# The causal mask of the row scores: added by VectorE together with the maximum, instead of by TensorE matmuls

### Which function is being tuned?

```python
w = jnp.einsum('bhqd,bhkd->bhqk', q, k) * inv
causal = jnp.tril(jnp.ones((S, S), jnp.float32))[None, None]
w = w * causal + NEG * (1.0 - causal)
w = jax.nn.softmax(w, axis=-1)
a_self = _merge_heads(jnp.einsum('bhqk,bhkd->bhqd', w, v)) @ w_oproj + b_oproj
...
cw = jnp.einsum('bhqd,bhkd->bhqk', q, ck) * inv
cw = jax.nn.softmax(cw + amask[:, None, None, :], axis=-1)
a_cross = _merge_heads(jnp.einsum('bhqk,bhkd->bhqd', cw, cv)) @ w_oproj + b_oproj
n = _ln(x + 0.5 * (a_self + a_cross), ln1_g, ln1_b)
```

### What does the change do?

The mask matmuls that opened banks 0 to 11 are gone, and the first score matmul of a bank clears it. The mask becomes a 128x256 f32 tile in SBUF (128 columns of zeros, then 128 columns with -1e30 above the diagonal). For each head of banks 0 to 11, VectorE's `tensor_tensor_reduce` adds the mask to the scores, multiplies by -1, writes the result back to the bank and takes the minimum into `mx`; a one-column memset stands ahead of the heads of each bank. Banks 12 to 17 keep their one reduction per bank.

```diff
--- before.py
+++ after.py
@@ -120,7 +120,8 @@
         g1s, be1s, g2s, be2s = (sb(n, [P, D]) for n in ("g1s", "be1s", "g2s", "be2s"))
         ident = sb("ident", [P, P])
         identb = sb("identb", [P, P], BF16)
-        causal = sb("causal", [P, 4, P], BF16)
+        causal = sb("causal", [P, S])
+        rtick = sb("rtick", [P, 12])
         half_pow = sb("half_pow", [P, TB])
         ones = sb("ones", [2, S], BF16)
         mask_i = sb("mask_i", [B, SE], I32)
@@ -445,21 +446,17 @@
                         pe.wait_ge(s_done, S_BANKS * s.n + m - SC_BANKS + 1)
                     if m < 8:
                         o = t[:, :].rearrange("p (a c) -> p a c", a=2)
-                        nc.tensor.matmul(o[:, :, P:S], identb[:, :], causal[:, 0:2, :], start=True, stop=False,
-                                         skip_group_check=True)
                         for a in range(2):
                             h = 2 * m + a
                             mm = nc.tensor.matmul(o[:, a, :], sq[0:R, h, P:S],
-                                                  sk[0:R, h, 0:S], start=False, stop=a == 1,
+                                                  sk[0:R, h, 0:S], start=a == 0, stop=a == 1,
                                                   skip_group_check=True)
                     elif m < 12:
                         o = t[:, :].rearrange("p (a c) -> p a c", a=4)
-                        nc.tensor.matmul(o, identb[:, :], causal[:, :, :], start=True, stop=False,
-                                         skip_group_check=True)
                         for a in range(4):
                             h = 4 * (m - 8) + a
                             mm = nc.tensor.matmul(o[:, a, :], sq[0:R, h, 0:P],
-                                                  sk[0:R, h, 0:P], start=False, stop=a == 3,
+                                                  sk[0:R, h, 0:P], start=a == 0, stop=a == 3,
                                                   skip_group_check=True)
                     else:
                         qb, run_ = divmod(m - 12, 3)
@@ -885,16 +882,20 @@
                     if m == 0:
                         wait(dve, m_low, s.n)
                     t = score_bank(m)
-                    if m < 8:
-                        src, dst = t[:, :].rearrange("p (a c) -> p a c", a=2), mx[:, 1, 0, 2 * m:2 * m + 2]
-                    elif m < 12:
-                        src, dst = t[:, :].rearrange("p (a c) -> p a c", a=4), mx[:, 0, 0, 4 * (m - 8):4 * (m - 7)]
+                    if m < 12:
+                        qb, heads, width, first = (1, 2, S, 0) if m < 8 else (0, 4, P, P)
+                        h0 = heads * (m if m < 8 else m - 8)
+                        v.memset(rtick[:, m:m + 1], 0.0)
+                        for e in range(heads):
+                            ins = v.tensor_tensor_reduce(t[:, e * width:(e + 1) * width], t[:, e * width:(e + 1) * width],
+                                                         causal[:, first:first + width], -1.0, 3e38, ALU.add, ALU.min,
+                                                         mx[:, qb, 0, h0 + e:h0 + e + 1])
                     else:
                         qb, run_ = divmod(m - 12, 3)
                         h0, h1_ = CROSS_RUN * run_, min(CROSS_RUN * run_ + CROSS_RUN, H)
                         src = t[:, 0:(h1_ - h0) * SE].rearrange("p (a c) -> p a c", c=SE)
-                        dst = mx[:, qb, 1, h0:h1_]
-                    v.tensor_reduce(dst, src, AX_X, ALU.max, negate=True).then_inc(s_done, 1)
+                        ins = v.tensor_reduce(mx[:, qb, 1, h0:h1_], src, AX_X, ALU.max, negate=True)
+                    ins.then_inc(s_done, 1)
 
             def max_parts(s):
                 dve.wait_ge(s_done, S_BANKS * (s.n + 1))
@@ -1024,15 +1025,15 @@
             g = nc.gpsimd
             g.memset(ident[:, :], 0.0).then_inc(const_pool, 1)
             g.memset(identb[:, :], 0.0).then_inc(const_pool, 1)
-            g.memset(causal[:, :, :], -1e30).then_inc(const_pool, 1)
+            g.memset(causal[:, :], -1e30).then_inc(const_pool, 1)
             g.memset(ptick[:, :], 0.0).then_inc(const_pool, 1)
             pool.wait_ge(const_pool, 4)
             for m in (ident, identb):
                 g.affine_select(out=m[:, :], in_=m[:, :], compare_op=ALU.not_equal, fill=1.0, base=0,
                                 pattern=[[-1, P]], channel_multiplier=1).then_inc(const_pool, 1)
 
-            g.affine_select(out=causal[:, :, :], in_=causal[:, :, :], compare_op=ALU.is_gt, fill=0.0, base=0,
-                            pattern=[[0, 4], [1, P]], channel_multiplier=-1).then_inc(const_pool, 1)
+            g.affine_select(out=causal[:, :], in_=causal[:, :], compare_op=ALU.is_gt, fill=0.0, base=-P,
+                            pattern=[[1, S]], channel_multiplier=-1).then_inc(const_pool, 1)
             pool.wait_ge(const_dve, N_CONST_DVE)
             pool.wait_ge(const_pool, N_CONST_POOL)
 
```

### What does the profiler show before the change?

How to read it: one execution, slowest core, us unless ns; L and a number is a source line. 1 busy time by engine, 2 the same in 40 slices (tenths; PEclk the granted TensorE clock), 3 DMA queues, 4 the chain that set the end, 5 groups by cost and what they waited for, 6 DMA issues and landing times.

```text
span 1684.6 us, 34435 instructions
## 1 busy us (share of the span) xinstructions
PE 1555.2 (92%) x11872; PEld 1182.4 (70%) x11904; DVE 1002.0 (59%) x2155; ACT 713.0 (42%) x1505; POOL 503.3 (30%) x620
## 2 busy tenths in 40 slices
PE   4689999999999999999999999999999999999886
PEld 2467767777777777767777776777777677777655
DVE  4366665566665566666556666656666655566641
ACT  1234444544344453444454344445434445443432
POOL 1233233323223332323332322333232333232220
PEclk7799999999999999999999999999999999999987
DMA  3632443332344342234333234434223443323300
GB/s 96 174 71 57 82 92 77 80 79 64 64 89 91 67 91 72 64 73 91 82 76 89 60 60 91 91 67 91 72 57 78 91 81 76 76 62 61 82 8 7
DMA packets 70352, 127.77 MB, mean 76 GB/s; under 512 B 12520, under 2 KB 50888, under 8 KB 63816
## 3 DMA queue, kind: packets, MB, share of 16 engines
q1 hardware_dynamic: 70216, 125.63, 34.3%
HBM read 87.14 MB, written 37.35 MB: 74 GB/s over the span
## 4 chain that ended last, share of the span: by engine, by line
PE 62%; issue 18%; POOL 6%; DVE 6%; ACT 5%; DMA 2%; SPq 0%; DVEq 0%; POOLq 0%; ACTq 0%
PE gc_bank L560 13%; PE gc_bank L548 7%; PE ga_bank L548 7%; PE ga_bank L513 6%; PE o_bank L428 5%; PE gc_bank L532 3%; POOL pf L1058 3%; PE gc_bank L581 3%; PE ga_bank L493 2%; PE gc_bank L525 2%; PE score_bank L468 2%; PE score_bank L461 2%; PE score_bank L403 2%; ACT pf L729 2%; PE score_bank L457 1%
## 5 line engine op out<-in xcount | busy, mean ns | idle before, releaser
L897 DVE TENSOR_REDUCE mx<-score_bank 128x2 f32<-128x512 f32 (+3 forms) x576 | 349.8, 650 | 114.5 <-PE score_bank L468 62.9
L729 ACT ACTIVATE pf<-score_bank 128x512 f32<-128x512 f32 (+1 forms) x640 | 347.0, 597 | 90.2 <-PE score_bank L403 80.6
L560 PE MATMUL gc_bank<-wm,hid 128*128 128x256 f32 x1024 | 261.6, 388 | 0.0
L741 ACT ACTIVATE qk_f<-ga_bank,bqk 128x256 f32<-128x256 f32 (+1 forms) x192 | 71.2, 422 | 376.5 <-PE ga_bank L513 368.8
L855 DVE STREAM_TRANSPOSE tu<-o_bank 128x512 f32<-128x512 f32 x128 | 91.8, 717 | 206.4 <-PE o_bank L428 206.4
L1068 POOL TENSOR_TENSOR qk_r<-qk_f,qk_p 128x1178 f32<-128x1178 f32 x32 | 77.5, 2423 | 426.5 <-DVE qk_p L957 426.5
L560 PEld LDWEIGHTS gc_bank<-wm,hid 128*128 128x128 f32 x1024 | 182.1, 190 | 21.7
L428 PE MATMUL o_bank<-pf,vx 128*32 128x256 f32 (+2 forms) x3072 | 166.8, 350 | 0.0
L1058 POOL TENSOR_SCALAR_AFFINE_SELECT pf<-pf 128x512 f32<-128x512 f32 x256 | 157.7, 640 | 0.0
L513 PE MATMUL ga_bank<-xTs,wqk 128*128 128x256 f32 x512 | 133.7, 397 | 9.7 <-DMA bqk<-in_b_qk 6.6
L548 PE MATMUL gc_bank<-nT,wfc 128*128 128x256 f32 x512 | 133.8, 395 | 0.7 <-ACT nT L756 0.7
(11 more groups left out here) (103 smaller groups left out, 2710.4 us busy)
## 6 DMA issues: line engine op xcount, KB each, us to landing
k_stack<-k_parts_scratch SPq DMA_DIRECT2D x192, 166.5 KB
k_parts_scratch<-qk_p SPq DMA_DIRECT2D x32, 499.5 KB, 4.1
q_parts_scratch<-qk_p SPq DMA_DIRECT2D x32, 384.0 KB, 2.6
q_stack<-q_parts_scratch SPq DMA_DIRECT2D x32, 384.0 KB
xTs<-in_x_chan SPq DMA_DIRECT2D x32, 256.0 KB, 2.6
q_stack<-q_parts_scratch SPq DMA_DIRECT2D x32, 256.0 KB
xt<-in_x_tok SPq DMA_DIRECT2D x32, 256.0 KB
out<-o_sb SPq DMA_DIRECT2D x32, 256.0 KB, 2.0
```

Of the source, the lines that this page charges most:

```text
L560: mm = nc.tensor.matmul(gc[1][:, t * D:(t + 1) * D], hid[:, f, t * P:(t + 1) * P], wm[:, f, :], start=f == 0 and t == 0, stop=f == FC - 1, ...
L729: nc.scalar.activation(dst[0:rows, col:col + 512], score_bank(S_BANKS + m)[0:rows, :], ACT.Exp, scale=HD ** -0.5).then_inc(t_done, 1)
L897: v.tensor_reduce(dst, src, AX_X, ALU.max, negate=True).then_inc(s_done, 1)
```

### How fast was the old version?

| | before |
|---|---|
| time, median of 3 runs (lowest to highest) | 1683.12 us (1681.85 to 1686.91) |
| profiled execution: its own time | 1686.3 us |
| its span | 1684.6 us |
| mean granted TensorE clock | 0.973 of full speed |
| TensorE matmuls busy (share, instructions) | 1555.2 us (92%, 11872) |
| VectorE busy | 1002.0 us (59%, 2155) |
| ScalarE busy | 713.0 us (42%, 1505) |
| GpSimd busy | 503.3 us (30%, 620) |
| row maxima (L897) | 349.8 us in 576 instructions |

### What was expected?

VectorE was taken to set the pace in the row-score stage, though TensorE is busy 92% of the span; 2.8 us per sequence times 32 gave 90 us, 1773 us, predicted as 1775 us, range 1735 to 1845 us.

### Faster or slower?

Slower: a run takes 4.3% more time than it did.

| | before | after |
|---|---|---|
| time, median (lowest to highest) | 1684.69 us (1681.85 to 1686.91), 4 runs | 1757.24 us (1755.38 to 1758.64), 4 runs |
| ratio, 95% interval | 1 | 1.0431 [1.0413, 1.0449] |
| profiled execution: its own time, span | 1686.3 us, 1684.6 us | 1756.95 us, 1755.1 us |
| mean granted TensorE clock | 0.973 | 0.947 |
| TensorE matmuls busy | 1555.2 us, 11872 | 1553.1 us, 11520 |

The kernel is 4.3% slower, some 73 us or 2.3 us per sequence; 1775 us was forecast. The change takes 12 x 32 = 384 mask matmuls out (the trace shows 352 fewer, as 32 of the wide ones are missing from the trace before), and TensorE is busy for as long as before.

What follows compares the result with a forecast made beforehand.

Steps and rivals of the forecast that it cites:

- The score stage is bound by VectorE through the three buffers: Row-score stage: a bank is refilled only after its maximum; TensorE already waited 15.7 us ahead of banks 0 to 7.
- A bank takes 0.9 us or 1.2 us instead of 0.68: VectorE's maxima, banks 0 to 11: two heads 0.9 us, four about 1.2 us; some 4 us more per sequence.
- 2.8 us per sequence lie on the path, 90 us: Delays at the output addition, layer norm and banks 8 to 14: 2.8 us per sequence, times 32, 90 us.
- 0.5 had been forecast: Banks 0 and 1 delay the output addition, for which TensorE waited 0.37 us, by 0.5 us.
- two thirds had been forecast: Banks 5 to 11: VectorE needs 7.5 us instead of 4.8; saved matmuls and slack give back about a third.
- The other side: VectorE, busy 59%, absorbs longer maxima; TensorE keeps most of its 1.8 us per sequence: about 1635 us; chance of faster 0.06.

### Why was the prediction right, and where its sum was not?

The main cause: VectorE's maxima of the causal banks became longer (0.76 us instead of 0.60 for a bank of two heads, 1.0 instead of 0.60 for one of four), and TensorE, which may refill one of three buffers only after its maximum has been taken, waits for them. That costs three things, told apart by runs. Each ratio is to the kernel before.

- **The pace of the maxima, 33 us.** With the loop written out in both kernels and the clock kept up by five useless matmuls per sequence in the changed one, the change cost 1.0142 - 0.9947 = 2.0%. By the periods: 50.33 us per sequence against 49.26 us, 1.07 us times 32 sequences = 34 us.
- **The fall of TensorE's clock, 30 us.** The written-out changed kernel had 1.0319, and with the five matmuls in its pause of 1.11 us 1.0142: 1.8%. The maxima of banks 0 and 1 opened a pause ahead of bank 3. Behind it the clock fell to 1.2 GHz in 15 of 26 sequences, and the eight matmuls of the output projection took 3.4 us instead of 2.0. The mask matmuls taken out have a part in this: put back beside VectorE's new maxima, with the loop as it was, they brought the clock not granted from 42.7 to 23.9 us. Why the clock falls in some sequences and not in others with the same waits is open.
- **Code fetch on VectorE, a net 10 us.** Twice as many instructions (4203 instead of 2155) made VectorE stand idle for 3.0 to 3.5 us each of the 13 times that the loop branches back, and its instruction packets grew from 10 to 78. Written out, the changed kernel was 1.1% faster, with fewer falls of the clock in that as well. The kernel before had the same trouble on TensorE and gained 0.5% when written out; the difference is what the change added. That code length alone does it was shown by the kernel before with 64 one-column memsets per sequence on VectorE: no slower maximum, but 41 us of idle stretches at the same place and 60 us more in all.

The three add up to 4.3% because each is a difference of neighbouring runs; taken away in another order they would share the sum differently, as a stretch of code fetch also makes the clock fall. The intervals of the single ratios are about 0.2% to each side, so each part is known to some 5 us at best.

Point by point:

- *The score stage is bound by VectorE through the three buffers; work taken from TensorE counts little there.* Right in the main. With the mask matmuls taken out and VectorE untouched the kernel before gained 26 us, a part of it its own code fetch; most sequences became 0.7 to 0.8 us shorter, of 1.8 us. With VectorE's part of the change alone the kernel took 1772.8 us, 16 us more than the changed kernel.
- *A bank takes 0.9 us or 1.2 us instead of 0.68.* Mis-sized on both sides. These are durations, and neighbouring instructions overlap. The step from start to start was 0.60 us before (three maxima in a row take 1.89 us, the last of them 0.68), and 0.76 and 1.0 us after. VectorE's added time is so 8 x 0.16 + 4 x 0.40 = 2.9 us per sequence, and not 4.
- *2.8 us per sequence lie on the path, 90 us.* This is the step that failed: 1.07 us do, 34 us. The two kernels with their loops written out show where. From bank 0 to the output projection 0.34 us are lost (0.5 had been forecast), from there to the transposes of n 0.15 us (0.5), and from there to the transposes of the maxima 0.58 us (1.8). VectorE's maxima of banks 5 to 11 took 6.2 us, against 7 x 0.60 = 4.2 us before: 2.0 us more. Two things absorbed most of that, by estimate. The mask matmuls taken out shorten this stretch by 0.65 us (11.17 to 10.52 us, in the kernel before with only these matmuls taken out). And VectorE had slack behind it, at the cross banks, which keep their one short reduction each: in the kernel before it waited there for TensorE, and after the change it used 25.9 us of this, 0.8 us per sequence, to catch up. By these estimates a quarter to a third of the added time stayed, where two thirds had been forecast; the trace of the kernel before had shown the slack. Before:

```profile
DVE mx L897 <- PE score_bank L468: 62.9, 155, 0.5
```

After:

```profile
DVE mx L897 <- PE score_bank L465: 37.0, 84, 0.8
```

- *No term for the clock and none for the length of the code.* Missed, and they are worth 40 us together. They made up for most of what the pace was oversized by, and so the time of 1757 us came near the forecast 1775 us. The sum was near by luck: 90 us of pace were forecast, and 33 us of pace and 40 us of something else were measured.
- *The other side, VectorE absorbing the longer maxima so that the kernel gets faster, 1635 us.* It did not happen as a whole: VectorE absorbed a part, as told, but most of its idle time lies in other stages (206.4 us in the kernel before ahead of the transposes of the attention output, in which it waits for TensorE).

### What carries over to other kernels?

Work moved from a busy engine to a half idle one is priced in the stage where it lands: by the step from start to start, and against the buffers that tie the two engines together. Look next at what a new pause of a microsecond does to TensorE's clock behind it, and at how many instructions the loop gains on each engine. An idle stretch put down to "issue", at each turn of the loop at its first instruction, with instruction packets moving in the middle of the loop, is the sign that the code no longer stays there. Here the two cost 40 us together, more than the 33 us of the slower pace.

### What did the runs show of the hardware?

- Loop code that is too long for an engine cost 3.0 to 3.5 us at each branch back on VectorE (4203 instructions in 32 sequences, two sequences per turn) and 1.5 to 2.3 us on TensorE. VectorE with 2155 instructions had none, and its queue then moved no instruction packet between 231 and 1570 us. In code written out, with no branch back, neither engine had any, although both kept fetching (62 and 92 packets in the changed kernel). TensorE had 29 stretches of 0.4 us there instead.
- Behind waits of 1.11, 0.37 and 0.24 us with short bursts of matmuls between, the clock fell to 1.2 GHz in 15 of 26 sequences; filling the first with useless matmuls made the kernel 25 us faster.
- `tensor_tensor_reduce` on a PSUM bank and an SBUF mask runs as two instructions of 455 and 140 ns at 256 columns, 328 and 140 ns at 128, but repeats every 0.38 and 0.25 us.
